# Cross-attention with two contexts: three-pass value products, ScalarE normalisation and a new load and call order

### Which function is being tuned?

```python
def _cma(x1, x2, ...):
    scale = e ** (-0.5)
    x1n = _ln(x1, ln1_g, ln1_b)
    x2n = _ln(x2, ln2_g, ln2_b)
    q = x1n @ Wq + bq
    k = x2n @ Wk + bk
    v = x2n @ Wv + bv
    attn = jax.nn.softmax(jnp.einsum('bqe,bke->bqk', q, k) * scale, axis=-1)
    ctx = jnp.einsum('bqk,bke->bqe', attn, v)
    return ctx @ Wo + bo
out_a = _cma(text, audio, ...)
out_v = _cma(text, video, ...)
output = out_a + out_v + text
residual = output
output = _ln(output, ln_g, ln_b) @ fc_W + fc_b
return output + residual
```

### What does the change do?

The first modality's value products get high and low parts and run in three passes like the second's. The contexts are normalised on ScalarE (scale and a new shift, made by GpSimd) instead of on VectorE. The two modalities' M go to different banks, and the wait of the second M for the first's products moves to the transposes of z1. The low parts of the new split are written by VectorE. The `qk` loads of the first modality and the first of the second come before x, and the other loads move as well. `z1` and `u_prod` no longer share their memory with `vo1_hi`. The semaphore of t is split in two. The eviction of t keeps its division (two on ScalarE, two on VectorE) and moves in the lists, which all get a new order.

```diff
-        M_banks = (prod, prod)
+        M_banks = (turn, prod)
...
-        SPLIT_VO = [(1, e) for e in range(EC)]
+        SPLIT_VO = [(m, e) for m in (0, 1) for e in range(EC)]
...
             load_qk(0, 0)
-            load_x(0)
             load_qk(0, 1)
             load_qk(0, 2)
             load_qk(0, 3)
+            load_qk(1, 0)
+            load_biases()
+            load_x(0)
+            load_qk(1, 1)
+            load_qk(1, 2)
             load_x(1)
-            load_qk(1, 0)
-            load_qk(1, 1)
+            load_qk(1, 3)
             load_ctx(0)
-            load_qk(1, 2)
-            load_qk(1, 3)
+            load_vo(0, 1)
+            load_vo(0, 0)
             load_ctx(1)
-            load_biases()
-            load_vo(0, 0)
-            load_vo(0, 1)
             load_vo(1, 0)
+            load_fc()
             load_vo(1, 1)
-            load_fc()
...
-                    if m == 1 and e == 0:
-                        pe.wait_ge(query_products, j + 1)
...
             def turn_z1(b):
                 pe.wait_ge(ident_ready, 1)
                 for k in range(DC):
+                    if b == 0:
+                        pe.wait_ge(query_products, k + 1)
...
             joined_weights(0, 0)
             joined_weights(0, 1)
-            turn_z1(0)
             joined_weights(0, 2)
             joined_weights(0, 3)
+            joined_weights(1, 0)
+            joined_weights(1, 1)
+            joined_weights(1, 2)
+            turn_z1(0)
+            joined_weights(1, 3)
             project_batch(0, 0)
             project_batch(1, 0)
-            joined_weights(1, 0)
-            joined_weights(1, 1)
             turn_z1(1)
             project_batch(0, 1)
             project_batch(1, 1)
             key_term(0)
-            joined_weights(1, 2)
+            row_terms()
             turn_z2(0)
             turn_z2(1)
-            joined_weights(1, 3)
+            key_term(1)
+            row_term_columns()
+            project(2)
             scores(0)
+            turn_z2(2)
+            turn_z2(3)
             scores(1)
-            row_terms()
-            project(2)
-            turn_z2(2)
-            key_term(1)
-            turn_z2(3)
-            row_term_columns()
             project(3)
+            turn_probs(0)
             output_weights(0)
             scores(2)
-            turn_probs(0)
+            turn_probs(1)
             scores(3)
             output_weights(1)
-            turn_probs(1)
             output_weights(2)
+            turn_probs(2)
             output_weights(3)
-            turn_probs(2)
+            turn_probs(3)
             context(0)
             context(2)
-            turn_probs(3)
+            constant_row(0)
             context(1)
+            output(0)
+            constant_row(1)
             context(3)
-            constant_row(0)
-            output(0)
             output(1)
-            constant_row(1)
+            turn_y(0)
             output(2)
-            turn_y(0)
+            turn_y(1)
             output(3)
-            turn_y(1)
             turn_y(2)
             linear(0)
+            turn_y(3)
             linear(1)
-            turn_y(3)
             linear(2)
             linear(3)
...
+            def norm_ctx(m):
+                act.wait_ge(ctx_shift_done, m + 1)
+                for n in range(TILES):
+                    copy(z2[:, m, n, :], z2[:, m, n, :], scale=ctx_rstd[:, m, n:n + 1],
+                         bias=ctx_shift[:, m, n:n + 1]).then_inc(z2_ready, 1)
...
-            def norm_ctx(m):
-                dve.wait_ge(ctx_rstd_done, m + 1)
-                for n in range(TILES):
-                    nc.vector.tensor_scalar(z2[:, m, n, :], z2[:, m, n, :], ctx_mv[:, m, n, 0:1],
-                                            ctx_rstd[:, m, n:n + 1], ALU.subtract, ALU.mult).then_inc(z2_ready, 1)
...
+                nc.gpsimd.tensor_tensor(ctx_shift[:, m], ctx_mv[:, m, :, 0], minus_one[:], ALU.mult).then_inc(ctx_neg, 1)
...
+                nc.gpsimd.tensor_tensor(ctx_shift[:, m], ctx_shift[:, m], ctx_rstd[:, m], ALU.mult).then_inc(ctx_shift_done, 1)
```

More of the change, by code:

```diff
@@ L112, in build @@
         minus_half = sb("minus_half", [P, 2 * TILES])
+        minus_one = sb("minus_one", [P, TILES])
         eps = sb("eps", [P, 2 * TILES])
@@ L117, in build @@
         ctx_ve, ctx_rstd = sb("ctx_ve", [P, 2, TILES]), sb("ctx_rstd", [P, 2, TILES])
+        ctx_shift = sb("ctx_shift", [P, 2, TILES])
         y_bn, y_mv = sb("y_bn", [P, TILES, 6]), sb("y_mv", [P, TILES, 2])
@@ L129, in build @@
         fill = sb("fill", [P, EC * W_COLS - DC * D])
[L130 to L133, removed]
+        z1 = sb("z1", [P, TILES, D])
+        u_prod = sb("u_prod", [P, DC + EC, D2 + 1])
         vo1_hi = sb("vo1_hi", [P, EC, W_COLS], F32R)
-        fill_z = sb("fill_z", [P, TILES * D + (DC + EC) * (D2 + 1) - EC * W_COLS])
         WA = sb("WA", [P, 2, 2, D2C, D], F32R)
@@ L188, in build @@
         ctx_bn_done, ctx_stats = sem("ctx_bn_done"), sem("ctx_stats")
-        ctx_ve_done, ctx_rstd_done = sem("ctx_ve_done"), sem("ctx_rstd_done")
+        ctx_neg = sem("ctx_neg")
+        ctx_ve_done, ctx_rstd_done, ctx_shift_done = sem("ctx_ve_done"), sem("ctx_rstd_done"), sem("ctx_shift_done")
         z2_ready = sem("z2_ready")
@@ L192, in build @@
         zc_full, zc_ready = sem("zc_full"), sem("zc_ready")
-        t_full, t_ready = sem("t_full"), sem("t_ready")
+        t_full, t_ready = sem("t_full"), [sem(f"t{m}_ready") for m in (0, 1)]
         s_full, max_ready, top_ready, bias_ready = sem("s_full"), sem("max_ready"), sem("top_ready"), sem("bias_ready")
@@ L374, in scores @@
                 m, b = divmod(k, B)
-                pe.wait_ge(t_ready, 2 * m + 2)
+                pe.wait_ge(t_ready[m], D2C)
                 pe.wait_ge(zc_ready, 2 * m + 2)
@@ L391, in output_weights @@
                 if m == 0:
-                    pe.wait_ge(t_ready, D2C + j + 1)
+                    pe.wait_ge(t_ready[1], j + 1)
                 else:
@@ L549, in hi_vo @@
                 act.wait_ge(M_full, 2 * DC)
-                if m:
-                    act.wait_ge(u_sums, 6)
+                if m == 0:
+                    act.wait_ge(bias_products, 2 * EC)
                 copy(vo_hi[m][:, e, :], vo[m][:, e, :]).then_inc(vo_hi_done[m][e], 1)
@@ L582, in evict_t @@
                 act.wait_ge(u_ready, m + 1)
-                copy(tT[:, k, :], t_banks[k][:], bias=u_col[:, m, j:j + 1]).then_inc(t_ready, 1)
+                copy(tT[:, k, :], t_banks[k][:], bias=u_col[:, m, j:j + 1]).then_inc(t_ready[m], 1)
             def evict_z2(k):
@@ L651, in _ @@
             bias_product(0, 1)
+            hi_M(0, 0)
             bias_product(0, 2)
+            hi_M(0, 1)
+            hi_M(0, 2)
+            hi_M(0, 3)
+            query_product(0, 0)
+            bias_product(0, 3)
+            query_product(0, 1)
+            query_product(0, 2)
+            query_product(0, 3)
             hi_z1(0, 0)
@@ L656, in _ @@
             hi_z1(0, 3)
[L657 to L665, removed]
+            hi_M(1, 0)
+            hi_M(1, 1)
+            bias_product(1, 0)
+            hi_M(1, 2)
+            hi_M(1, 3)
+            bias_product(1, 1)
+            bias_product(1, 2)
+            bias_product(1, 3)
+            query_product(1, 0)
+            query_product(1, 1)
             hi_z1(1, 0)
@@ L669, in _ @@
             hi_z1(1, 3)
-            bias_product(1, 0)
-            bias_product(1, 1)
+            query_product(1, 2)
+            hi_vo(0, 2)
+            query_product(1, 3)
+            norm_ctx(0)
             evict_t(0)
             evict_t(1)
-            bias_product(1, 2)
+            row_terms()
             evict_z2(0)
+            hi_vo(0, 3)
             evict_z2(1)
[L677 to L687, removed]
+            hi_vo(0, 1)
+            norm_ctx(1)
+            hi_vo(1, 3)
+            hi_fc(0)
+            hi_vo(0, 0)
+            exp(0)
+            hi_vo(1, 2)
+            normalise(0)
             hi_vo(1, 1)
             evict_z2(2)
-            exp(0)
-            hi_vo(1, 2)
-            hi_fc(0)
             evict_z2(3)
-            hi_vo(1, 3)
-            normalise(0)
-            evict_probs(0)
+            hi_vo(1, 0)
+            exp(1)
             hi_fc(1)
+            normalise(1)
+            hi_fc(2)
             hi_WA(0)
-            exp(1)
-            normalise(1)
+            hi_fc(3)
             exp(2)
             hi_WA(1)
+            normalise(2)
+            evict_probs(0)
             exp(3)
+            evict_probs(1)
             hi_WA(2)
[L705 to L708, removed]
             evict_probs(2)
+            normalise(3)
             hi_WA(3)
-            normalise(3)
             hi_row(0)
@@ L716, in _ @@
             hi_c(1)
+            constant_row(0)
             hi_c(2)
-            constant_row(0)
+            constant_row(1)
+            centre_y(0)
             hi_c(3)
-            centre_y(0)
```

(89 more changed lines are left out.)

### What did one profiled run look like?

How to read it: one execution, slowest core, us unless ns; L and a number is a source line. 1 busy time by engine, 2 the same in 40 slices (tenths; PEclk the granted TensorE clock), 3 DMA queues, 4 the chain that set the end, 5 groups by cost and what they waited for, 6 DMA issues and landing times.

```text
span 98.5 us, 1392 instructions; the slowest of 8 cores (95.9 to 98.5 us)
## 1 busy us (share of the span) xinstructions
PE 91.9 (93%) x460; PEld 75.2 (76%) x460; DVE 56.8 (58%) x128; ACT 45.5 (46%) x96; POOL 37.7 (38%) x48
## 2 busy tenths in 40 slices
PE   5981999999899999999999999999999999999990
PEld 5951798998799875887478846888888787888880
DVE  1015361993959899489102894994708828640931
ACT  5021263910628962636929865967532325242000
POOL 6003000079850249510892000004572299983000
PEclk9999669999999999999999999999999999999999
DMA  1999999999999500000000000000000000000154
GB/s 19 300 221 306 271 295 362 296 325 314 308 333 313 197 3 0 7 0 0 0 0 0 0 0 0 0 0 0 0 0 7 0 0 0 3 0 0 69 220 144
DMA packets 4477, 10.62 MB, mean 108 GB/s; under 512 B 499, under 2 KB 755, under 8 KB 4470
## 3 DMA queue, kind: packets, MB, share of 16 engines
q1 hardware_dynamic: 4326, 10.51, 33.5%
q10 hardware_dynamic: 144, 0.02, 0.1%
HBM read 9.48 MB, written 1.05 MB: 107 GB/s over the span
## 4 chain that ended last, share of the span: by engine, by line
PE 87%; DMA 8%; DVE 1%; SPq 1%; issue 0%; ACT 0%
PE prod L287 41%; PE turn L287 38%; DMA qk<-in_qk_dram 8%; PE turn L317 2%; PE turn L461 1%; PE prod L370 1%; PE prod L422 1%; PE prod L461 1%; PE turn L422 1%; PE turn L370 1%; DVE z L891 0%; DVE z1T L734 0%; SPq L231 0%; ACT z1T L545 0%; SPq L228 0%
## 5 line engine op out<-in xcount | busy, mean ns | idle before, releaser
L287 PE MATMUL prod<-qk 128*128 128x258 f32 x64 | 16.1, 401 | 2.5 <-DMA qk<-in_qk_dram 2.5
L287 PEld LDWEIGHTS prod<-qk 128*128 128x128 f32 x64 | 12.2, 199 | 4.6 <-DMA qk<-in_qk_dram 2.9
L287 PE MATMUL turn<-z1T,M 128*128 128x256 f32 (+1 forms) x72 | 12.4, 325 | 0.4 <-DVE z1T L734 0.4
L287 PEld LDWEIGHTS turn<-z1T,M 128*128 128x128 f32 x72 | 10.4, 188 | 1.9 <-issue 0.6
L997 POOL TENSOR_TENSOR vo_lo<-vo,vo_hi 128x770 fp32r<-128x770 f32 x4 | 7.2, 1824 | 5.8 <-ACT vo_hi L545 5.8
L1000 POOL TENSOR_TENSOR u_prod<-u_prod 128x514 f32<-128x514 f32 x6 | 7.0, 1160 | 6.0 <-ACT u_prod L545 5.7
L734 DVE TENSOR_TENSOR z1T<-turn,z1T 128x256 fp32r<-128x256 f32 (+1 forms) x10 | 4.5, 473 | 5.9 <-ACT z1T L545 5.9
L545 ACT ACTIVATE u_prod<-qk 128x257 f32<-128x257 f32 x8 | 4.0, 511 | 7.8 <-DMA qk<-in_qk_dram 7.1
L287 PE MATMUL turn<-vo 128*128 128x512 f32 x16 | 7.2, 591 | 0.0
L997 POOL TENSOR_TENSOR row_parts<-c_row,row_parts 128x512 fp32r<-128x512 f32 x1 | 1.3, 1270 | 15.3 <-ACT row_parts L545 15.3
L545 ACT ACTIVATE z1T<-turn 128x256 fp32r<-128x256 f32 (+1 forms) x10 | 3.9, 429 | 6.2 <-PE turn L317 6.1
(11 more groups left out here) (129 smaller groups left out, 203.9 us busy)
## 6 DMA issues: line engine op xcount, KB each, us to landing
qk<-in_qk_dram SPq DMA_DIRECT2D x8, 385.0 KB, 10.1
vo<-in_vo_dram SPq DMA_DIRECT2D x4, 770.0 KB, 17.0
x_in<-in_x_dram SPq DMA_DIRECT2D x2, 512.0 KB, 8.1
fcW<-in_L_xattn_fc_W_dram SPq DMA_DIRECT2D x1, 1024.0 KB, 18.7
out_dram<-z SPq DMA_DIRECT2D x3, 256.0 KB, 3.3
z<-in_ctx_dram SPq DMA_DIRECT2D x1, 512.0 KB, 12.4
z<-in_fside_BxSxS_dram SPq DMA_DIRECT2D x1, 512.0 KB, 14.2
out_dram<-z SPq DMA_DIRECT2D x2, 128.0 KB, 1.9
```

The costliest lines, as they stand in the source:

```text
L287: return nc.tensor.matmul(out, l, r, start=start, stop=stop)
```

### How fast was the old version?

| | |
|---|---|
| timed runs | 98.55, 98.71, 100.27 us, median 98.71 us |
| profiled execution | slowest core (7) spans 98.5 us, the other seven 95.9 to 96.7 us; its time is given as these spans only |
| TensorE busy | 91.9 us (93%) |
| VectorE, ScalarE, GpSimd busy | 56.8 us (58%), 45.5 us (46%), 37.7 us (38%) |
| chain that ended last | TensorE 87%, DMA 8% |
| TensorE waiting for a `qk` load | 2.5 us on core 7, 1.9 us on core 0 |
| mean granted clock | core 7 0.983, the others 0.999 to 1.000 |

### What happened to the run time?

New time over old: 1.134, so slower.

The kernel after takes 111.86 us (median of 5 executions, 111.80 to 111.94); the kernel before takes 98.56 us beside it (98.46 to 100.27). The ratio is 1.134, with a 95% interval of 1.131 to 1.138. The forecast was 94.7 us, with a range of 93.2 to 97.0 us. Ratios here compare executions in which neither die was slower than the other; where a kernel loses its clock only now and then, the text counts its executions instead.

The account below looks back on a forecast made before the run. The prediction took TensorE to bound the kernel: 98.7 − 1.6 (gap) − 1.8 (clock) − 1.3 (value products) + 1.0 (stalls) = 95.0 us, set slightly lower at 94.7 us for the staggered softmax; range 93.2 to 97.0 us.

Parts of the forecast that it names:

- TensorE sets the end: Whole kernel: TensorE is busy 91.9 of 98.5 us on the slowest core, so only its matmuls, gaps and clock can shorten it.
- two value products in three passes instead of fp32 save 1.3 us: First modality's value products: one takes 3.44 us in fp32, 2.78 us in three passes; two change, 1.3 us less.
- TensorE's gap of 1.9 us for the second slice: Start, between the first two query and key weight slices: loading x later keeps about 1.6 of the 1.9 us.
- ScalarE's extra 6.5 us: From 30 to 55 us: four high-part copies and eight normalisations more on ScalarE, allowed 1.0 us of new TensorE stalls.
- a more widely staggered softmax: Softmax behind matmuls: the new order staggers it more, so the likeliest time is 94.7 us, slightly below the 95.0 us sum.
- Without the gap I expect most of those 1.8 us back: Core 7's clock, 0.65 between 10 and 12.5 us after its longer gap: closing the gap was to save 1.8 us.
- The base of the sum: The 98.7 us time of the kernel before, from which all the forecast's savings were subtracted.
- The strongest way to the other side: ScalarE's loaded queues stall TensorE four or five microseconds, its clock falls in a gap, 100.5 us; chance of slower 0.04.

### Why was the prediction wrong?

The main cause of the slowdown is TensorE's granted clock. With the load of x no longer between the first two slices of the query and key weights, all cores run the joined weight products, in fp32 and on real data, without a break behind the warm-up; at 10 to 13 us pairs of cores fall to 0.81 of the clock and stay there. Zeros for the query weights, with the same instructions in the same order, kept the clock and took 96.94 us where the kernel after took 111.96 us on the same chip: 15.0 us. A wait of 0.3 to 1.7 us behind the first slice, and nothing else, gave a median of 98.07 us in ten executions on another chip, though five of ten fell on the chip of the zeros. The kernel before with only its start made as dense fell in three of four executions, to about 117 us, where none of its 19 plain executions on that chip fell.

- **TensorE sets the end, and two value products in three passes instead of fp32 save 1.3 us.** Right. Where the clock held, a product of a modality's value weights takes 2.79 us against 3.44 us before, twice 0.65 us.
- **TensorE's gap of 1.9 us for the second slice goes, 1.6 us of it are kept.** Right in kind, less in size. The second slice is there in time. But core 0 waits 1.0 us for a later slice, up to 15.8 us, that is loaded behind x, and core 2 waits 1.0 us for the normalised x ahead of its transposes. So about 0.9 us is kept.
- **ScalarE's extra 6.5 us may cost 1.0 us of new stalls.** ScalarE had the work (busy 51.9 us against 45.5 us) and TensorE waited for it nowhere at full clock, so this term is nothing. The three terms together still fit, by luck: core 0 spans 96.7 us before and 94.7 us after, 2.0 us less where −1.6 − 1.3 + 1.0 = −1.9 us was forecast, because the gap gave 0.7 us too little and ScalarE took 1.0 us less. The last 0.3 us of the forecast, for a more widely staggered softmax, rested on no row, and no run singles it out.
- **"Without the gap I expect most of those 1.8 us back" (the clock).** This is the step that failed. The prediction read only one side of the gap: a core that idles 2.5 us can fall to the lower clock. The other side is what the runs showed: with eight cores dense from the start, pairs of cores fall to 0.81 for the rest of the kernel. On the die that fell, core 4 spans 110.0 us where core 0 of the same execution spans 94.7 us. Of these 15.3 us, 14.5 us is TensorE's busy time (103.9 against 89.4 us): about 1.1 us of it a stretch at 0.51 (3.76 us on core 7 for twelve records that take 2.63 us at 0.81), and some 13 us matmuls at 0.81, twelve passes in 3.15 us instead of 2.79 us, an fp32 joined slice in 2.12 us instead of 1.74 us. The other 0.8 us is waits: core 4 waits 2.1 us for a low part of the value weights ahead of the stretch at 0.51, core 0 waits 1.0 us for a slice and some 0.2 us more elsewhere.
- **The base of the sum was wrong as well.** It took 1.8 us of clock loss off the median of 98.7 us, but the profiled execution with the slow core (span 98.5 us) must be the one timed at 100.27 us: the device time lies 1.8 to 1.9 us above the longest span, as 95.83 us stands over 94.0 us in the run on two cores. The median held no such loss. With the clock kept, the kernel after would take about 94.9 + 1.9 = 96.8 us, an estimate from its own cores at full clock and near the 96.94 us of the run with zeros (0.984 of the kernel before beside it). So the forecast of 94.7 us would have been 2 us too low even then, and the change was worth 2% and not 4%.
- **The strongest way to the other side** named stalls by ScalarE of 4 to 5 us and a lower clock in one of them, 100.5 us. There is such a stall and such a stretch, but the stall is VectorE's, 2.1 us long, and occurs only after the clock has already fallen. Two VectorE operations on two elements took 1.50 and 1.74 us instead of 0.27 and 0.16 us while GpSimd subtracted two tiles. With the low part behind them three calls earlier in VectorE's list the cores at 0.83 span 105.5 to 106.8 us instead of 108 to 110 us, on another chip and with no trace of such an execution.

Two rivals are out. The value products and ScalarE's work don't bring the clock down: it falls at 10 to 11 us, when ScalarE is idle (0.00 us busy on core 4 from 9 to 12 us), and the first of these products starts at 48 us; and the kernel before with only its start made dense has neither of these changes and fell too. A single core's density is not enough either: the same program on two cores kept the clock and spanned 93.3 and 94.0 us, in the one execution made.

What stays open is why all nine executions of one kernel fell and few of another, and how much of that is the chip: moving one call of VectorE at about 47 us, long after the falls seen in the traces, left three of nine executions at full clock, on another chip. With the wait behind the first slice the clock fell later (16 to 17 us) or not at all, and the length of the dense stretch and the number of products in it were never told apart. And with three warm-up matmuls fewer, and in the profiled execution no gap of over 0.4 us between the first four slices, none of four fell (97.35 us, 0.980 of the kernel before beside it, with an interval of 0.974 to 0.985).

### What carries over to other kernels?

When all cores of a chip run the same program, a gap of TensorE near the start may be what keeps the clock up: before closing it, look at the granted clock of all cores and of several executions, and price a fall to 0.81 (here 13% on three-pass products, 22% on fp32 ones) beside the gain. Take losses and gains from one execution's spans, and don't take a slow core's excess off a median that never had it. A list that an engine works off in order can be free of waits at full clock and hold one at a lower clock, so look for tiny VectorE instructions that take as long as a GpSimd subtraction beside them.

### What did the runs show of the hardware that was not expected?

- The fall to 0.81 can come in pairs of cores (0 and 1, 2 and 3, 4 and 5, 6 and 7), with their neighbours on the same die untouched: with the wait behind the first slice, cores 2, 3, 6 and 7 ran at 0.83 to 0.84 and spanned 108.7 to 110.1 us, cores 0, 1, 4 and 5 spanned 95.3 to 95.5 us at full clock. The Trainium skill, page "TensorE: Matmul & The Clock Gate", section "Seeing it yourself", says that the limit takes the whole die; the measurement differs, and decides here.
- It depends on the operands: with zero query weights, one of the two operands of each joined product, it stayed at 1.00. By the same section of the Trainium skill all-zero operands don't trip the limiter; the run fits that. So does the run on two cores, in one execution, with its sentence that one or two busy cores never trip it.
- Once fallen, the clock did not come back in any profiled execution: on core 4 a wait of 2.1 us at 51 us was followed by 0.51, and then by 0.81 again up to the end. It is not the warm-up level of 1.2 GHz, which the kernel shows as well: 0.51 from 54.0 to 57.5 us.
- VectorE operations with both inputs in SBUF ended only when GpSimd's subtractions did, 1.50 and 1.74 us for two elements per partition. Both times are within 0.02 us on every fallen core of the profiled executions of the kernel after and of the kernel with the wait; on the cores at full clock the two took 0.25 to 0.28 and 0.16 us. The Trainium skill, page "SBUF — State Buffer", section "🔬 SBUF: two separate sides", says that a VectorE operation with two SBUF inputs and a GpSimd operation that reads SBUF take a shared port pair under an exclusive lock, and that the later one waits for the whole of the other; the ends at about 50.1 and 51.9 us agree.
